# Slots of the router computed on GpSimd instead of VectorE

**Profiler page.** One profiled execution on the slowest core, in us unless ns is written; L12 is line 12 of the kernel. 1 busy time (PEld: TensorE's weight loads), 2 busy tenths in 40 slices (PEclk: granted clock), 3 DMA queues, 4 the chain that ended last, 5 costly groups with the idle time before them and its releaser, 6 DMA issues. The chain is left out here.

```text
span 519.4 us, 7049 instructions
## 1 busy us (share of the span) xinstructions
PE 436.5 (84%) x2192; PEld 318.9 (61%) x2192; DVE 488.2 (94%) x471; ACT 383.3 (74%) x819; POOL 424.9 (82%) x222
## 2 busy tenths in 40 slices
PE   6999799889888999999977888898893835677786
PEld 4858655557556667556556766567582824567554
DVE  3779999998999999999899999999899999999994
ACT  1468939686997756878998868598996976876550
POOL 1026949999859479898969999999979899999993
PEclk9999999999999999999987799999997866798999
DMA  8709622847259950373046400001205402100001
GB/s 267 279 30 395 246 80 82 282 154 254 91 196 323 351 197 27 141 266 135 21 158 219 174 1 0 1 20 43 61 24 171 154 21 61 61 2 0 22 28 73
DMA packets 21476, 66.38 MB, mean 128 GB/s; under 512 B 2784, under 2 KB 3040, under 8 KB 19264
## 3 DMA queue, kind: packets, MB, share of 16 engines
q1 hardware_dynamic: 18336, 57.02, 31.1%
q0 software_dynamic: 2256, 8.13, 4.4%
q10 hardware_dynamic: 848, 0.79, 0.5%
HBM read 53.74 MB, written 12.19 MB: 127 GB/s over the span
## 5 line engine op out<-in xcount | busy, mean ns | idle before, releaser
L538 POOL TENSOR_TENSOR st<-st,cb 128x1024 f32<-128x1024 f32 x127 | 297.6, 2360 | 34.2 <-DVE st L860 22.3
L860 DVE TENSOR_TENSOR_SCAN st<-dA,st 128x1024 f32<-128x1024 f32 x128 | 289.6, 2271 | 0.3 <-ACT dA L641 0.3
L641 ACT ACTIVATE dA<-dl,ch 128x255 f32<-128x255 f32 x512 | 212.5, 465 | 46.4 <-DVE st L860 46.0
L1067 PE MATMUL yp<-cst,st 128*128 128x128 f32 x1024 | 139.3, 292 | 22.9 <-POOL st L538 22.9
L1067 PEld LDWEIGHTS yp<-cst,st 128*128 128x128 f32 x1024 | 126.1, 152 | 32.8 <-POOL st L538 28.9
L849 DVE TENSOR_TENSOR st<-wp,bb 128x1024 f32<-128x1024 f32 x102 | 121.7, 1194 | 2.9 <-PE yp L1067 1.4
L1064 PE MATMUL mp<-shared,yd 128*128 128x256 f32 (+1 forms) x224 | 62.2, 432 | 3.6 <-ACT yd L764 2.3
L529 POOL TENSOR_TENSOR st<-wsb,bb 128x1024 f32<-128x1024 f32 x25 | 59.0, 2358 | 0.0
L1064 PE MATMUL mp<-shared,xgt 128*128 128x512 f32 x120 | 54.2, 595 | 2.8 <-DMA ebr<-in_exp_b 1.0
L1064 PEld LDWEIGHTS mp<-shared,yd 128*128 128x128 f32 x224 | 44.0, 203 | 15.8 <-issue 6.7
L1064 PE MATMUL mp<-wg,xnt 128*128 128x512 f32 x112 | 50.7, 599 | 2.9 <-DVE ur L894 1.5
(11 more groups left out here) (129 smaller groups left out, 401.9 us busy)
## 6 DMA issues: line engine op xcount, KB each, us to landing
shared<-in_exp_w SPq DMA_DIRECT2D x15, 1024.0 KB, 5.2
bb<-bc_by_state SPq DMA_DIRECT2D x16, 512.0 KB, 4.5
cb<-bc_by_state SPq DMA_DIRECT2D x16, 512.0 KB, 5.7
tokens_by_expert<-xr POOLq DMA_DIRECT2D x1, 3840.0 KB, 14.4
fg<-tokens_by_expert SPq DMA_DIRECT2D x15, 256.0 KB, 5.5
ebr<-in_exp_b SPq DMA_DIRECT2D x15, 256.0 KB, 6.3
expert_rows<-yr SPq DMA_DIRECT2D x15, 256.0 KB, 2.0
shared<-in_x SPq DMA_DIRECT2D x8, 256.0 KB, 8.0
```

The lines of the kernel that those rows point to most:

```text
L538: nc.gpsimd.tensor_tensor(st[:, q % R_STATE, :], st[:, q % R_STATE, :], cb[:, c * CW:(c + 1) * CW], ALU.mult).then_inc(cm_done, 1)
L641: last = nc.scalar.activation(dA[q % 2][:, n * STEPS + 1:(n + 1) * STEPS], dl[:, i % R_DELTA, 1:STEPS], ACT.Exp, scale=ch[:, j, at:at + 1])
L860: nc.vector.tensor_tensor_scan(st[:, q % R_STATE, :], dA[q % 2][:, :], st[:, q % R_STATE, :], 0.0, ALU.mult, ALU.add).then_inc(scan_done, 1)
L1067: return nc.tensor.matmul(o, src, ident, is_transpose=True, start=start, stop=stop, skip_group_check=True)
```

**Timings so far.**

- time, median of 3 runs: 522.77 us (520.88 to 526.12)
- the profiled execution's own time, and its span: 521.21 us, 519.4 us
- VectorE (DVE) busy: 488.2 us, 94%
- TensorE (PE) busy: 436.5 us, 84%
- GpSimd (POOL) busy: 424.9 us, 82%
- ScalarE (ACT) busy: 383.3 us, 74%
- mean granted clock of TensorE: 0.943

**Task.**

```python
xn = layernorm(x)                                   # 4 x 256 tokens, 512 wide
s  = mamba_block(xn)                                # in-projection, convolution, scan over 16 states, out-projection
selected = argmax(softmax(xf @ gate_w.T + gate_b))  # 8 experts, one for each token
for j in range(8):
    yj  = xf @ expert_w[j].T + expert_b[j]
    out = out + where(selected == j, yj, 0.0)
x = x + s * silu(out)
```

**Modification.** The five operations that compute the slots (rank, expert's offset, choice of the chosen expert's column, sum over the experts, cast) leave VectorE's list. GpSimd does the same in seven: three tensor operations on 64 columns, the sum over eight experts as three halving additions (32, 16 and 8 columns), and a copy with cast. A semaphore `counted` hands over after VectorE's last operation of `route`; `routed`, which the first scatter also waits for, now stands for the table of experts alone.

```diff
--- before.py
+++ after.py
@@ -370,7 +370,7 @@
         b_spread = sem("b_spread")
         delta_done, w_done, wp_done = sem("delta_done"), sem("w_done"), sem("wp_done")
         y_taken = sem("y_taken")
-        routed = sem("routed")
+        routed, counted, pool_chain = sem("routed"), sem("counted"), sem("pool_chain")
         out_done, tail_mul, tail_done, chain = sem("out_done"), sem("tail_mul"), sem("tail_done"), sem("chain")
         last_half = sem("last_half")
 
@@ -530,6 +530,26 @@
                                         bb[:, c * CW:(c + 1) * CW].rearrange("p (n t) -> p n t", n=NC),
                                         ALU.mult).then_inc(pb_done, 1)
 
+            links = [0]
+
+            def link(ins):
+
+                links[0] += 1
+                ins.then_inc(pool_chain, 1)
+                pool.wait_ge(pool_chain, links[0])
+
+            def slots():
+
+                te = "p (t e) -> p t e"
+                rank = eq[:, :].rearrange(te, e=EXPERTS)
+                link(nc.gpsimd.tensor_tensor(rank, cnt[:, 0:NE].rearrange(te, e=EXPERTS),
+                                             tot[:, :].rearrange("p (e t) -> p t e", e=EXPERTS), ALU.add))
+                link(nc.gpsimd.tensor_tensor(rank, rank, s8[:, 4, :].unsqueeze(1).broadcast_to([P, TT, EXPERTS]), ALU.add))
+                link(nc.gpsimd.tensor_tensor(eq[:, :], eq[:, :], oneh[:, :], ALU.mult))
+                for w in (EXPERTS // 2, EXPERTS // 4, 1):
+                    link(nc.gpsimd.tensor_tensor(rank[:, :, 0:w], rank[:, :, 0:w], rank[:, :, w:2 * w], ALU.add))
+                link(nc.gpsimd.tensor_copy(slot[:, :], rank[:, :, 0]))
+
             for q, tasks in PLAN:
                 if 0 <= q < CHUNKS - 1:
                     i, c = divmod(q, CH)
@@ -581,6 +601,9 @@
                             pool.wait_ge(wp_done, p)
                             pool.wait_ge(pb_done, on_gpsimd(2 * CH * p))
                         nc.gpsimd.tensor_tensor(wsb[:, :], pair(dl, p, R_DELTA), pair(ur, p, R_U), ALU.mult).then_inc(w_done, 1)
+                    if t[0] == "RP":
+                        pool.wait_ge(counted, 1)
+                        slots()
                     if t[0] == "SC":
 
                         if t[1] == 0:
@@ -937,18 +960,9 @@
                 link(nc.vector.tensor_tensor_scan(s8[:, 3, :], cst[:, C_ONE:C_ONE + EXPERTS], s8[:, 2, :], 0.0,
                                                   ALU.mult, ALU.add))
                 link(nc.vector.tensor_tensor(s8[:, 4, :], s8[:, 3, :], s8[:, 2, :], ALU.subtract))
-                link(nc.vector.tensor_scalar(s8[:, 4, :], s8[:, 4, :], float(P), None, ALU.mult))
+                nc.vector.tensor_scalar(s8[:, 4, :], s8[:, 4, :], float(P), None, ALU.mult).then_inc(counted, 1)
 
             def place():
-
-                te = "p (t e) -> p t e"
-                rank = eq[:, :].rearrange(te, e=EXPERTS)
-                link(nc.vector.tensor_tensor(rank, cnt[:, 0:NE].rearrange(te, e=EXPERTS),
-                                             tot[:, :].rearrange("p (e t) -> p t e", e=EXPERTS), ALU.add))
-                link(nc.vector.tensor_tensor(rank, rank, s8[:, 4, :].unsqueeze(1).broadcast_to([P, TT, EXPERTS]), ALU.add))
-                link(nc.vector.tensor_tensor(eq[:, :], eq[:, :], oneh[:, :], ALU.mult))
-                link(nc.vector.tensor_reduce(s8[:, 5, :], rank, AX.X, ALU.add))
-                link(nc.vector.tensor_copy(slot[:, :], s8[:, 5, :]))
 
                 cmp = big[:, :].rearrange("p (k e) -> p k e", e=EXPERTS)
                 link(nc.vector.tensor_tensor(cmp, s8[:, 3, :].unsqueeze(1).broadcast_to([P, ETILES, EXPERTS]),
```

**Outcome.** Run time went up by 0.56%.

The changed kernel took 525.91 us (median of 20 runs, 521.37 to 531.46) against 522.25 us (20 runs, 520.09 to 526.12). The ratio is 1.0056, 95% interval 1.0033 to 1.0078: about 2.9 us lost. The twenty times form two groups, ten from 521.4 to 524.4 and ten from 527.5 to 531.5; none of the kernel before was over 526.2. The mean granted clock of TensorE was 0.931 to 0.947 in the ten faster executions and 0.917 to 0.931 in the ten slower ones. The traced execution, 524.31 us with a span of 522.2 us, lies at the top of the lower group.

A forecast was written before the change was run, and what follows sets the result against it. VectorE was taken to set the pace, busy 94% of the span. Nothing gained and 0 to 1 us lost, likeliest 0.4 us on 522.77, gave 523.2 us, 8 in 10 between 520.0 and 526.5.

The forecast's parts named there:

- The cost of the seven operations: Seven chained slot operations on GpSimd: about 0.4 us each, 2.9 us in all, bounds 1.0 to 4.7.
- The start of the scatters: First scatter on GpSimd near 72.5 instead of 71.73 us, 0.8 us later; bounds 1.0 earlier to 2.6 later.
- VectorE keeps nothing of the 1.29 us: Slot operations leaving VectorE, 69.35 to 70.64 us, let the next scan start 1.29 us earlier; VectorE not expected to keep it.
- the convolution near 79 us: At 78.96 us VectorE's wait for ScalarE's first convolution tap grows from 0.57 to about 1.9 us.
- The slack: GpSimd's product ends at 109.71, its scan starts at 110.16: 0.45 us slack, so some 0.35 us of delay reach VectorE.
- The expert loads: Expert loads wait for all scatters, so start 0.8 us later; the first tiles may hold VectorE a little.
- the worst case: Operations at 668 ns, scatters 2.6 us later, late expert loads costing some 4 us more: 529 us; over 1% slower: 0.07.

**Why the forecast held, and where its steps failed.**

The forecast was no change that matters, 523.2 us within 520.0 to 526.5; measured were 525.91 us, a ratio of 1.0056 (1.0033 to 1.0078). The direction and the range held. The size of the loss did not: 0.4 us was the likeliest case, and some 2.9 us were lost. That the median lies inside the range is in part luck: six later executions of the same changed kernel had a median of 528.07 us, 1.0123 of the kernel before (1.0083 to 1.0163), outside of it.

**The main cause.** After the change GpSimd's first scatter starts at 73.00 us and not at 71.73, and everything behind it on GpSimd is as late. TensorE, which takes its list in order, then stands idle 1.97 us for the C product of chunk 6, where it stood 0.63 us. That wait passes about 1 us on to VectorE by itself. The larger part of the loss comes from TensorE's granted clock: in a part of the executions it falls from full speed (2.4 GHz) to 0.50 (1.2 GHz) right behind this wait. In one execution of the changed kernel the next four groups of matmuls then took 17.1 us for 13.8, VectorE waited 3.56 us for them, and the time was 528.53 us. A kernel with the slots still on VectorE and only the w product held back showed the same fall, to 0.50 from 84 to 88 us, behind a wait of 1.94 us. Three extra matmuls that keep TensorE busy through the wait test this. They were put on top of eight others before the router, which alone cost the kernel before nothing (0.9989, 0.9972 to 1.0007). With all eleven the changed kernel took 523.00 us, 1.0012 of the kernel before (0.9992 to 1.0033), and in the trace the clock stayed at 1.00 behind the wait; with the eight alone it was 1.0064 (1.0038 to 1.0089). The difference of the two, 0.5%, is an estimate of the clock's share, from two chips. What is left for the delay itself is less certain: the three matmuls were not tried in the kernel before, which has slow executions of its own, and the fastest of the twelve with all eleven took 522.11 us, against 520.48 of the kernel before on that chip.

**The cost of the seven operations: held.** Put at 2.9 us, between 1.0 and 4.7; measured 2.32 us, 0.32 to 0.35 us for 64 columns. The Trainium skill, GPSIMD Engine Reference, section 3.1, has a two-input elementwise operation about twice as long on GpSimd as on VectorE. The traces agree for large tiles (2361 against 1198 ns for a multiply of 1,024 columns) and show less for small ones (0.32 against 0.23 us at 64 columns).

**The start of the scatters: missed, 0.8 us forecast, 1.3 measured.** The sum counted the slot operations and forgot what stood behind them. In GpSimd's list the slots come ahead of the product w = delta*u of the next pair of units, 1.26 us, which had run at 64.65 us, ahead of GpSimd's wait for the router. The kernel's order list shows it. With this product put ahead of the slots again, and nothing else altered, the kernel took 523.52 us, 1.0020 of the kernel before (0.9995 to 1.0045), but three of twelve executions still took 527.5 to 531.7 us. The parts were also measured singly, with the eight extra matmuls before the router in place. With the slots left on VectorE and only the w product held back, the ratio was 1.0029 (1.0010 to 1.0049). The rest is the slots' own: with w early and the slots on GpSimd it was 1.0024 (1.0002 to 1.0046). There the first scatter started at 72.55 us, the 0.8 us late that were forecast, though by other terms: 2.3 us of operations and 0.68 us from the last of them to the scatter, where the forecast had 2.9 us of operations and nothing behind them.

**VectorE keeps nothing of the 1.29 us: held, at another place.** It was to lose them at the convolution near 79 us, in a wait of 1.9 us. It lost them at the product at 73.56, which waited 1.42 us for ScalarE's copy of the late w. In both kernels in which w ran ahead of the slots the forecast wait appears as said, 1.83 us.

**The slack: missed.** The forecast read it at the product that GpSimd makes for a scan at 110 us, 0.45 us. The delay arrived sooner and by another way: TensorE's wait of 0.63 us for GpSimd was in the trace before, so there was no slack at all; TensorE's list moved by 1.3 us, and VectorE waited 1.06 us at 97 us for a ring buffer. Where 0.35 us were said to reach VectorE, 0.95 us were there at 120 us.

**The expert loads: late as said, by 1.29 us and not 0.8, without a longer wait for the first tiles in the trace.** They were also to hold VectorE a little, or in the worst case on several tiles. In the traced execution of 524.31 us VectorE waited 1.31 us for the first tile, where it had waited 1.44 us before.

**The clock: not thought of.** The range was drawn from durations of one trace, in which no low clock lay near 82 us. The Trainium skill, TensorE: Matmul & The Clock Gate, Part 1, says that activity releases a throttle that is the default, and that the number of matmuls at the low clock varies from run to run of the same kernel. The traces agree: of two executions of the changed kernel with nearly the same wait (1.97 and 1.94 us), one kept a granted clock of 1.00 and the other stood at 0.50 from 84 to 88 us.

**What stays open.** How often the clock falls, and why behind one wait and not behind another. With the scatters alone held back by one multiply, TensorE waited 1.75 us, and ten of twelve executions took 521.2 to 523.1 us, two about 530. The changed kernel with waits of 1.9 us lost 0.56% in one set of runs and 1.23% in another, and the low clock before the router was seen to add about 1.1 us in one execution. The mean clock of an execution doesn't settle it: the kernel before took 521.14 us at a mean of 0.925, so where the low stretch lies seems to matter. No trace was had of an execution of the kernel before near its upper end (526 us).

**What to carry to other kernels.**

When work is moved onto an engine that is idle in a wait, read that engine's whole list up to the next hand-over: what used to run in the wait now runs after it, and its time adds to the delay. Slack is measured at the first engine that already waits, here TensorE with its wait of 0.63 us, not at the nominal consumer. Where a wait of the matmul engine grows, look at the granted clock of several executions before costing it as the wait alone; keeping that engine busy through the wait is a direct test, best done in the kernel before as well.

**What the runs showed of the hardware.**

- A wait of TensorE of less than 2 us was followed by a fall of its granted clock to 0.50 in some executions (1.94 us in two kernels, 1.30 us in a third) and not in others (1.97 and 1.75 us).
- The clock also fell without a wait: behind a run of 32 matmuls of 8 columns, 45.56 to 49.20 us, it stood at 0.69 and then 0.50 from 50 to 54 us. With 256-column matmuls between them it stayed at 1.00 in four traces, and in a fifth the mean from 50 to 56 us was 0.78.
- An indirect DMA on GpSimd started 0.68 us after the end of GpSimd's own cast of its indices where it stood right behind the cast, and 0.30 us after VectorE's last operation of the table before the change.
- A chain of dependent 64-column operations on GpSimd advances by 0.40 us a step, of which 0.32 are the operation.
